# Contexts of two attention steps in one burst, and the projections at other places

### Which function is being tuned?

```python
qkv = x @ Wqkv.T + bqkv                          # q, k, v by heads
qp = relu(einsum('bhtd,hdm->bhtm', q_ch, proj))  # features
kp = relu(einsum('bhtd,hdm->bhtm', k_ch, proj))
aw = einsum('bhtm,bhsm->bhts', qp, kp) * mask    # scores in a chunk
out = (ctx_hist + einsum('bhts,bhsd->bhtd', aw, v_ch)) / (norm_hist + aw.sum(-1) + DELTA)
...                                              # carry kp v and kp to the next chunk
return out @ Wout.T + bout
```

### What does the change do?

The contexts of steps 0 and 1 are made in one burst in step 2, and those of steps 2 and 3 in one burst in step 0 of the next tile; `aw` has three buffers in place of two (steps 1 and 3 share one). The q projection goes in front of the features of step 0, into the bank of the contexts; the k projection goes behind the features of step 0; the v projection and the output projection go in front of the features of step 2, the latter into a score bank; the transposition goes behind the features of step 2. Steps 1 and 3 have neither contexts nor jobs. ScalarE and VectorE follow in their order.

```diff
--- before.py
+++ after.py
@@ -195,7 +195,8 @@
         qk_part = [sb("qk_high", [P, 2, T], F32R), sb("qk_low", [P, 2, T], F32R)]
 
         qk_stack = sb("qk_stack", [P, 2, GROUPS, T], F32R)
-        aw = [sb(f"aw{i}", [P, NSEQ, 2, 2, AW]) for i in range(2)]
+        aw_odd = sb("aw_odd", [P, NSEQ, 2, 2, AW])
+        aw = [sb("aw_zero", [P, NSEQ, 2, 2, AW]), aw_odd, sb("aw_two", [P, NSEQ, 2, 2, AW]), aw_odd]
         ctxT = [sb(f"ctxT{i}", [P, T]) for i in range(2)]
         ctxv = sb("ctxv", [P, T])
         den = sb("den", [P, T])
@@ -222,7 +223,8 @@
         DIAG_BANK = [[bk[2], bk[3]], [bk[0], bk[1]]]
         CROSS_BANK = [bk[4], bk[5]]
         Q_BANK, KEY_BANK = [bk[0], bk[4]], [bk[1], bk[5]]
-        JOB_BANK = bk[2]
+        JOB_BANK, WOUT_BANK = bk[2], bk[3]
+        AW_FREED = (-1, 0, 0, 1)
         PY_BANK, PTOK_BANK = bk[3], bk[6]
         C_BANK = bk[6]
 
@@ -543,9 +545,9 @@
 
                 for e in range(2):
                     act.wait_ge(cross_psum, 2 * (GROUPS * i + g) + e + 1)
-                    if e == 0 and not (first and g < 2):
-                        act.wait_ge(aw_used, GROUPS * i + g - 1)
-                    nc.scalar.copy(aw[g % 2][:, :, e, :, P:S],
+                    if e == 0 and not first or e == 0 and g == 3:
+                        act.wait_ge(aw_used, SETS * i + AW_FREED[g])
+                    nc.scalar.copy(aw[g][:, :, e, :, P:S],
                                    CROSS_BANK[e][:, :].rearrange("p (b y t) -> p b y t", b=NSEQ, y=2)).then_inc(cross_ready, 1)
 
             def qk_high(i, a, src=X_BANK):
@@ -557,7 +559,7 @@
                                      bias=bqk_sb[:, a:a + 1]).then_inc(qk_high_ready, 1)
 
             def ctx_copy(i, o, first=False):
-                act.wait_ge(aw_used, GROUPS * i + 2 * (o + 1))
+                act.wait_ge(aw_used, SETS * i + o + 1)
                 if not first:
                     act.wait_ge(placed, 16 * PLACES * i)
                 if not first and o == 1:
@@ -571,18 +573,20 @@
 
             def attn_body(i, after, first=False, second=False, before_last=False, last=False):
                 for g in range(GROUPS):
+                    if g == 0 and not last:
+                        qk_high(i + 1, 0, C_BANK)
                     if g < 3:
                         features(i, g + 1, first)
                     elif not last:
                         features(i + 1, 0, False)
+                    if g == 0 and not last:
+                        qk_high(i + 1, 1)
                     if first and g == 1:
                         normalise(NT + 2, 2)
                     if g == 2 and not last:
                         rows_copied(i + NT + 2, xnTh if before_last else anTh)
                     if g == 3 and not (before_last or last):
                         normalise(i + NT + 3, after)
-                    if g < 2 and not last:
-                        qk_high(i + 1, g)
                     cross_copied(i, g, first)
                     if g == 0 and not first:
                         ctx_copy(i - 1, 1, second)
@@ -1111,9 +1115,9 @@
                 for b in range(NSEQ):
                     for e in range(2):
                         dve.wait_ge(diag_psum, 4 * (GROUPS * i + g) + 2 * b + e + 1)
-                        if b == 0 and e == 0 and not (first and g < 2):
-                            dve.wait_ge(aw_used, GROUPS * i + g - 1)
-                        blocks = aw[g % 2][:, b, e, :, :].rearrange("p y (k t) -> p y k t", t=P)[:, :, 0:3:2, :]
+                        if b == 0 and e == 0 and (g == 3 or not first):
+                            dve.wait_ge(aw_used, SETS * i + AW_FREED[g])
+                        blocks = aw[g][:, b, e, :, :].rearrange("p y (k t) -> p y k t", t=P)[:, :, 0:3:2, :]
                         V.tensor_tensor(blocks, DIAG_BANK[b][e][:, :].rearrange("p (y k t) -> p y k t", y=2, k=2),
                                         causal[:, :].unsqueeze(1).unsqueeze(1).to_broadcast([P, 2, 2, P]),
                                         ALU.mult).then_inc(diag_ready, 1)
@@ -1169,17 +1173,19 @@
             def attn_body(i, par, after, first=False, second=False, before_last=False, last=False):
 
                 for g in range(GROUPS):
-                    if g == 1 and not last:
+                    if g == 0 and not last:
+                        qk_low(i + 1, 0, C_BANK)
+                    if g == 2 and not last:
                         values(i + 1, 1 - par)
+                    if g == 2 and not (first or second):
+                        attn_finished(i - 2, i - 2, WOUT_BANK)
                     if g < 3:
                         key_features(i, g + 1, first)
                     elif not last:
                         key_features(i + 1, 0, False)
                     diag_masked(i, g, first)
-                    if g < 2 and not last:
-                        qk_low(i + 1, g)
-                    if g == 3 and not (first or second):
-                        attn_finished(i - 2, i - 2)
+                    if g == 0 and not last:
+                        qk_low(i + 1, 1)
                     if g == 2 and not (before_last or last):
                         dve.wait_ge(shift_ready, i + 1)
                         stats(i + NT + 3, after)
@@ -1435,7 +1441,7 @@
                     pe.wait_ge(diag_ready, 4 * GROUPS * NT)
                 ffn_hidden(t, 0, odd)
                 if first:
-                    context(NT - 1, GROUPS - 1, 1, False)
+                    contexts(NT - 1, 1, 1)
                 else:
                     ffn_output(u - 1, 5)
                 ffn_hidden(t, 1, odd)
@@ -1470,10 +1476,10 @@
                     for k in range(5, K2):
                         ffn_output(u, k)
 
-            def projected(i):
+            def projected(i, dst=X_BANK):
                 pe.wait_ge(ctxn_ready, i + 1)
                 for r in range(SUB):
-                    last = mm(X_BANK[:, r * P:(r + 1) * P], ctxnT[:, r * P:(r + 1) * P], wout_p[:, :],
+                    last = mm(dst[:, r * P:(r + 1) * P], ctxnT[:, r * P:(r + 1) * P], wout_p[:, :],
                               start=True, stop=True)
                 last.then_inc(attn_psum, 1)
 
@@ -1525,62 +1531,60 @@
                             if b == 1 and y == 1:
                                 last.then_inc(cross_psum, 1)
 
-            def context(i, g, par, first):
-
-                o, y = divmod(g, 2)
-                if g == 0:
+            def contexts(i, o, par):
+
+                if o == 0:
                     pe.wait_ge(v_ready, i + 1)
-                if y == 0 and not (first and g == 0):
-                    pe.wait_ge(ctxT_ready, SETS * i + o)
-                pe.wait_ge(diag_ready, 4 * (GROUPS * i + g + 1))
-                pe.wait_ge(cross_ready, 2 * (GROUPS * i + g + 1))
-                for b in range(NSEQ):
-                    for half in range(2):
-                        for j in range(HG):
-                            scored = aw[g % 2][:, b, j % 2, j // 2, :]
-                            at = y * 2 * HG * VW + (o * HG + j) * VW
-                            keys = v_aug[par][:, 2 * b + half, at:at + VW]
-                            rows = slice(j * VW, (j + 1) * VW)
-                            if half == 0:
-                                mm(C_BANK[rows, b * S:(b + 1) * S], keys, scored[:, 0:S], start=(y == 0 and b == 0),
-                                   stop=False, tile_position=(0, j * VW), skip_group_check=True)
-                            else:
-                                last = mm(C_BANK[rows, b * S + P:(b + 1) * S], keys, scored[:, S:AW], start=False,
-                                          stop=True, tile_position=(0, j * VW), skip_group_check=True)
+                pe.wait_ge(ctxT_ready, SETS * i + o)
+                pe.wait_ge(diag_ready, 4 * (GROUPS * i + 2 * o + 2))
+                pe.wait_ge(cross_ready, 2 * (GROUPS * i + 2 * o + 2))
+                for y in range(2):
+                    for b in range(NSEQ):
+                        for half in range(2):
+                            for j in range(HG):
+                                scored = aw[2 * o + y][:, b, j % 2, j // 2, :]
+                                at = y * 2 * HG * VW + (o * HG + j) * VW
+                                keys = v_aug[par][:, 2 * b + half, at:at + VW]
+                                rows = slice(j * VW, (j + 1) * VW)
+                                if half == 0:
+                                    mm(C_BANK[rows, b * S:(b + 1) * S], keys, scored[:, 0:S], start=(y == 0 and b == 0),
+                                       stop=False, tile_position=(0, j * VW), skip_group_check=True)
+                                else:
+                                    last = mm(C_BANK[rows, b * S + P:(b + 1) * S], keys, scored[:, S:AW], start=False,
+                                              stop=True, tile_position=(0, j * VW), skip_group_check=True)
                 last.then_inc(aw_used, 1)
 
```

(69 more changed lines are left out.)

### What did one profiled run look like?

One profiled execution on the slowest core, in us unless ns is written; L12 is line 12 of the kernel. 1 busy time (PEld: TensorE's weight loads), 2 busy tenths in 40 slices (PEclk: granted clock), 3 DMA queues, 4 the chain that ended last, 5 costly groups with the idle time before them and its releaser, 6 DMA issues.

```text
span 911.5 us, 25681 instructions
## 1 busy us (share of the span) xinstructions
PE 875.0 (96%) x8466; PEld 628.1 (69%) x8466; DVE 696.8 (76%) x1998; ACT 569.9 (63%) x1071; POOL 444.4 (49%) x504
## 2 busy tenths in 40 slices
PE   1999999999998999999999999999999999999997
PEld 1565566566665777777777777877786777777775
DVE  6888888866667778778777878887778777777774
ACT  1465666555454766666666666666546787787775
POOL 8345343799951121322112222222017888888884
PEclk9999999999999999999999999999999999999999
DMA  8200000000003344343333444444410000000000
GB/s 202 47 0 12 0 0 0 1 0 0 0 0 93 95 117 115 99 108 98 99 99 101 115 115 98 109 115 115 107 35 24 24 23 12 23 23 12 23 23 24
DMA packets 46789, 52.56 MB, mean 58 GB/s; under 512 B 8032, under 2 KB 25952, under 8 KB 46752
## 3 DMA queue, kind: packets, MB, share of 16 engines
q1 hardware_dynamic: 44736, 51.60, 21.7%
q10 hardware_dynamic: 2016, 0.47, 0.3%
HBM read 5.58 MB, written 4.19 MB: 11 GB/s over the span
## 4 chain that ended last, share of the span: by engine, by line
PE 85%; DVE 6%; ACT 4%; issue 2%; POOL 2%; DMA 1%; SPq 1%; POOLq 0%; DVEq 0%; ACTq 0%
PE bank L1512 13%; PE bank L1294 7%; PE bank L1545 6%; PE bank L1296 6%; PE bank L1295 6%; PE bank L1327 6%; PE bank L1523 6%; PE bank L1368 6%; PE bank L1493 4%; PE bank L1428 3%; PE bank L1548 3%; PE bank L1289 3%; PE bank L1424 2%; PE bank L1426 2%; PE bank L1425 2%
## 5 line engine op out<-in xcount | busy, mean ns | idle before, releaser
L1117 DVE TENSOR_TENSOR aw<-bank,causal 128x512 f32<-128x512 f32 x256 | 159.1, 684 | 48.5 <-PE bank L1512 47.5
L1512 PEld LDWEIGHTS bank<-qf,kf 64*128 64x128 f32 x2048 | 123.6, 189 | 19.6 <-issue 6.7
L1512 PE MATMUL bank<-qf,kf 64*128 64x128 f32 x2048 | 135.8, 279 | 1.3 <-DVE kf L1167 1.0
L548 ACT COPY aw<-bank 128x512 f32<-128x512 f32 x128 | 68.8, 590 | 76.2 <-PE bank L1523 76.2
L722 POOL TENSOR_TENSOR anTl<-xnT,anTh 128x512 fp32r<-128x512 f32 x14 | 18.0, 1287 | 192.2 <-ACT anTh L570 192.2
L531 ACT ACTIVATE qf<-bank 128x512 f32<-128x512 f32 x128 | 69.4, 595 | 51.7 <-PE bank L1493 51.6
L703 POOL TENSOR_TENSOR ez<-two,z 128x32 f32<-128x32 f32 x16 | 94.0, 5874 | 8.1 <-DVE z L1080 8.1
L811 POOL TENSOR_TENSOR ez_all<-two,z_all 128x32 f32 x16 | 86.7, 5449 | 1.0 <-DVE z_all L1007 1.0
L1545 PE MATMUL bank<-aw,v_aug 128*32 128x256 f32 x1024 | 80.2, 385 | 0.0
L1327 PE MATMUL bank<-qf,w_clean 128*128 128x512 f32 x128 | 69.7, 629 | 0.0
L1523 PE MATMUL bank<-qf,kf 64*128 64x128 f32 x1024 | 68.1, 272 | 0.0
(11 more groups left out here) (227 smaller groups left out, 2223.2 us busy)
## 6 DMA issues: line engine op xcount, KB each, us to landing
qk_stack<-qk_high SPq DMA_DIRECT2D x128, 128.0 KB, 2.7
qk_stack<-qk_low SPq DMA_DIRECT2D x128, 128.0 KB, 2.7
den<-ctxT SPq DMA_DIRECT2D x32, 128.0 KB, 2.1
ctxv<-ctxT SPq DMA_DIRECT2D x32, 128.0 KB, 2.0
out_x<-x_all SPq DMA_DIRECT2D x16, 256.0 KB, 2.3
x_all<-in_L_attn_x SPq DMA_DIRECT2D x7, 512.0 KB, 7.1
w_clean<-in_L_ffn_W SPq DMA_DIRECT2D x2, 256.0 KB, 3.9
x_all<-in_L_attn_x SPq DMA_DIRECT2D x2, 256.0 KB, 5.9
```

What stands on the lines that cost most here:

```text
L548: nc.scalar.copy(aw[g % 2][:, :, e, :, P:S], CROSS_BANK[e][:, :].rearrange("p (b y t) -> p b y t", b=NSEQ, y=2)).then_inc(cross_ready, 1)
L1117: V.tensor_tensor(blocks, DIAG_BANK[b][e][:, :].rearrange("p (y k t) -> p y k t", y=2, k=2), causal[:, :].unsqueeze(1).unsqueeze(1).to_bro ...
L1512: last = mm(DIAG_BANK[b][e][:, at:at + P], k[rows, cols], q[rows, cols], start=True, stop=True)
```

### How long did it take before?

| what | us |
|---|---|
| median of 3 runs (lowest, highest) | 912.49 (911.39, 914.82) |
| profiled execution: time, span | 913.23, 911.5 |
| TensorE busy | 875.0 (96%) |
| VectorE, ScalarE, GpSimd busy | 696.8, 569.9, 444.4 |
| 480 to 560 us of the span (attention): TensorE, VectorE, ScalarE busy | 79.70, 64.45, 51.62 |

### What was predicted before the run?

TensorE was taken to bound the attention (79.7 of 80 us busy); 0.8 us of gains against 0.95 of costs gave +0.15 us a tile, 2 us over fourteen full tiles: 914.5 us, no change, range 906 to 921.

### Faster or slower?

Slower: a run takes 1.1% more time than it did.

The changed kernel takes 922.95 us (median of four runs, 917.99 to 923.54) against 911.94 us: a ratio of 1.0106, with a 95% interval of 1.0069 to 1.0142. It is slower by about 11 us, where 2 were forecast.

A forecast was written before the change was run, and what follows sets the result against it.

The forecast's parts named there:

- about nothing more: At the ends of the attention, outside the fourteen full tiles: the change adds about nothing to the time.
- 0.8 us of gains: Per tile: fewer turns 0.5 us, the last burst's longer run 0.16, and waiting in step 2 0.17.
- 0.95 of costs: Per tile: features with nothing behind them in steps 1 and 3, 0.35 us; TensorE's wait behind step 3, some 0.6.
- The four bursts of contexts, joined into two: Contexts of a tile: same work, four turns fewer at about 0.1 us each, part of the 0.5 us estimate.
- the v and output projections, now side by side: Projections standing together: one or two turns fewer at about 0.1 us each, part of the 0.5 us estimate.
- The forecast cost of features without a job behind them: Steps 1 and 3: nothing stands behind the features, so that wait comes twice a tile, costing 0.35 us.
- the 0.17 saved in step 2: Step 2: diagonal scores lose 0.17 us of waiting (2.23 instead of 2.06 us), as nothing stands between features and scores.
- The wait in step 0 for ScalarE's copies: Behind step 3, no contexts cover the cross-score copies; 0.9 us of q projection fills the gap, TensorE waits some 0.6 us.
- The rival for slower: Steps 1 and 3: VectorE's crowded work holds the keys up by 0.3 us a tile more, ending at 920 us; slower 0.31.

### Why was the prediction wrong?

**The main cause: one wait moved in front of the features in the first attention tile.** The kernel goes through the attention in 16 tiles. ScalarE evacuates the q projection of the next tile into rows from which this tile's stacked copies are still being transferred, so it waits for them. The change put that evacuation in front of the evacuation of the features. In the first tile the transfers end only at about 294.5 us of the span. ScalarE waited 6.39 us for them, and VectorE, whose half of the evacuation needs ScalarE's, 6.11 us; the features behind it had been computed by about 291.2 us. TensorE stood for 2.94 us and then worked at a granted clock of 0.50 to 0.60 until 305 us. From its first features to those in step 3 the first tile took 29.41 us instead of 22.24, 7.17 of the 9.3 us between the two profiled spans. With the old order restored in that one tile, the changed kernel took 915.5 us instead of 922.95; with the new order put into the first tile of the kernel before, that one took 916.72 us instead of 912.42.

**The step that failed** is the one that set the ends of the attention, beyond fourteen full tiles, at "about nothing more". The sum was made from one tile in the middle, and no reason was given for leaving the first one out. In the middle tile of the kernel before, the transfers had ended at about 512.4 us when ScalarE came to the q evacuation at 513.81, so its wait cost nothing there. In the first tile they were still running, and the profile before showed that: ScalarE waited 3.00 us for them at the same instruction, until 295.17 us. That cost TensorE little, since nothing was queued behind it that TensorE needed soon. Moving an instruction whose wait was hidden is what had to be priced.

**The clock was not in the sum either.** When the waiting was filled with 32 repeated score matmuls, the clock was at 1.00 from 295 us on and the changed kernel took 918.93 us instead of 922.95, although its evacuations were as late as before. In the two profiles 3.46 of the first tile's 7.17 us went away with it: about half of the loss was the low clock around the idling, and the other half the idling itself. The Trainium skill, "TensorE: Matmul & The Clock Gate", section "What's actually happening", puts it so: "the default state is throttled, and activity releases the throttle". The trace agrees: the granted clock was 0.50 in the stretch from 300 to 305 us, after the waits, and 1.00 in the same stretch when the wait was filled. The share isn't fixed, though: the fastest execution of the changed kernel took 917.99 us without any filling, and part of the low clock lay ahead of the long wait (the features at 290.01 us already took 1.22 us instead of 0.73).

**The steady tile came out right, in part by luck.** Forecast were 0.8 us of gains and 0.95 of costs, so +0.15 us a tile. Over the fourteen tiles behind the first the profile shows +2.38 us, 0.17 a tile. The four bursts of contexts, joined into two, gave 0.44 us (5.92 to 5.48), and the v and output projections, now side by side, 0.19. The forecast cost of features without a job behind them came as priced (the diagonal scores of a tile grew from 7.71 to 7.89 us, the forecast 0.35 less the 0.17 saved in step 2). The wait in step 0 for ScalarE's copies was 0.37 us instead of the forecast 0.6 (the q and k projections with it went from 1.80 to 2.17 us). A wait that was not forecast made up for the difference: by the trace the scores in step 2 now stand until VectorE has added the finished projection (the transposition with that wait takes 0.80 instead of 0.58 us). So two errors of 0.23 and 0.22 us cancel. Nor is the 0.17 the same in every tile. In three of the early ones ScalarE still waited 0.96, 1.02 and 0.61 us for the transfers, and one of these took 25.56 us; from 402 us on a tile takes 24.74 to 24.84 us, about 0.1 more than the 24.70 before. In the middle of the kernel before TensorE was busy for 79.7 of 80 us, so there was hardly any waiting to remove, and the places that the joined bursts left uncovered gave back what they saved.

**The rival for slower was another one.** VectorE's masks, statistics and reciprocals were feared to hold the keys up by 0.3 us a tile in the short steps 1 and 3. In the tile of the timeline the key evacuation starts 0.90 us behind the start of the features (515.22 against 514.32), no later than in step 1 (0.91 us), and the diagonal scores then take 2.24 us in both. That cost did not come.

**What stays open.** With the old order in the first tile the changed kernel is still 0.39% slower than the one before (0.25 to 0.52%), some 3 us. Its profiled span is 3.7 us longer than that of the kernel before: 2.4 us lie in the fourteen tiles and 1.3 us in the first tile, with another wait, of 2.44 us, where the cross copies stand behind the q evacuations. These parts were read from the traces, not taken apart by runs. Nor was the order on ScalarE changed apart from that on VectorE, and why the clock was low ahead of the long wait is not shown.

### What carries over to other kernels?

When an evacuation with a wait of its own moves ahead of others on the same engine, price it in the first iteration, where the transfers that it waits for may still be running, and not only in the steady loop. Look in the profile before for the idle time in front of the instruction that moves: 3.00 us there were free only because nothing needed soon was queued behind it. And a TensorE that is already 99.6% busy in the loop (79.70 of 80 us) has little to gain from joined bursts: the 0.44 us a tile were used up by new waits in the same tile, and one wait at the start cost 7.17 us.

### What did the runs show of the hardware?

- Repeating 32 matmuls lowered the median by about 4 us (922.95 to 918.93): with work put into a wait of TensorE the granted clock was 1.00 from 295 us on, where it had been 0.60 and then 0.50.
- Of four executions of the changed kernel the fastest (917.99 us) had a mean granted clock of 0.996 and the others (922.49 to 923.54 us) one of 0.991 to 0.994. So the low clock differs from one execution to the next, and the time with it.
- A double burst of column-tiled contexts, 64 matmuls, takes 2.74 us against 1.44 for one of half the length: joining two saves 0.14 us, by estimate the price of one turn between forms of matmul (from 64-row scores to contexts and back).
